# Residual rows of an attention and mixture-of-experts layer: added by an accumulating DMA in the last stage, the output projection copied out by ACT

## Chip, cores and metric

The kernel runs on one core of one Trainium2 chip. The metric is the device time of one execution in microseconds (us). Engines are called PE (TensorE), DVE (VectorE), ACT (ScalarE), POOL (GpSimd) and SP (SyncE); L616 is line 616 of the kernel before.

## What is computed

The reference, cut to what matters (16 sequences of 256 tokens, width 256, so 4096 rows of 256 f32; 16 heads of 16; 16 experts, 4 for each token):

```python
x = L0_attn_hidden_states                      # (16, 256, 256) f32
xn = _layernorm(x, axis=-1)
x = x + _L0_attn_ref(xn, ...) + _L0_ffn_ref(xn, ...)

# _L0_attn_ref: causal attention with a slope bias on a compressed key/value row
return out @ w_o.T                             # the output projection

# _L0_ffn_ref
topk_w, topk_idx = jax.lax.top_k(softmax(x @ gate_w.T), 4)
shared = _silu_mul(x @ shared_gate_up.T, SI) @ shared_down.T * sigmoid(x @ shared_gate_vec.T)
return shared + sparse                         # sparse: the 4 chosen experts, weighted
```

Every output row is thus the sum of the input row `x` (the residual), the projected attention output, four weighted expert rows and a gated shared row.

## The kernel before, in words

Every engine has one instruction stream, written out by hand; engines meet at semaphores (`wait_ge`, `then_inc`) and execute in order. The program has three stages.

**Attention.** One sequence `n` takes one period of six supersteps (`s` = 0 to 5), and the functions of neighbouring sequences are interleaved by `supersteps()`: each engine walks the same list and issues what belongs to its step. The output projection of a sequence is done by PE (`projected`, end of superstep 5) into PSUM bank 7 (`BANK_X[1]`). At superstep 0 of the next period DVE's `base_rows` (L1014) reads the bank, scales it, adds the residual rows `xres` of that sequence and writes `base` in SBUF. PE's `keys` needs the same bank again and waits for `base_done`. SP stores `base` to the DRAM tensor `base_d` (L454) and then loads the residual rows of the next sequence into `xres` (L456; the first of them at L419). At superstep 0 ACT has `peaks` (L676, a small copy that PE's transposes feed), then `outputs_kept(.., 1)` (L682, a copy of attention outputs), then two `exps` (L670), and at superstep 1 `keys_hi` (L688). In every second period DVE computes `slot` (L901), where the tokens' rows go, and POOL scatters 10 and then 6 tiles of normalised rows to DRAM by indirect DMAs (L567), 128 rows each.

**Experts.** A loop over 144 tiles of 128 rows: SP loads a tile and stores its result into `y_d`, PE, ACT and DVE work in between.

**Last stage.** Eight groups of 512 tokens. The shared feed-forward layer runs on PE, ACT and DVE in 48 steps, six to a group (`shared_up`, `shared_down`; `shared_silu` L790, `shared_hi` L801; `shared_mul` L1139, `shared_lo` L1148). Beside it POOL gathers the expert rows of the group from `y_d`: 4 tiles of 4 indirect DMAs of 128 rows (L616). DVE adds them, each times its weight, to `yout` (`expert_sum`, L1157: step 3 + 6g for the first tile of group g, one tile to a step) and at step 8 + 6g adds the shared part (`tokens_out`, L1166). `yout` has three buffers. It is filled by SP from `base_d` (`base_load`, L496), for groups 0 to 2 before the expert loop, and for group g + 3 after group g has been stored (L518) and this store has landed. From group 2 on, POOL waits before the gathers of tile t of group g until DVE has added tile t of group g - 2 (`acc_done`), since `yg` has two buffers. POOL begins the gathers when all expert tiles are stored (`ys_done`).

```python
if k == 0:                                     # expert_sum, before
    dve.wait_ge(base_in[g % 3], 16 * (g // 3 + 1))
    dve.wait_ge(yg_in[g % 2 * TT + t], 64 * (g // 2 + 1))
```

Of the kernel before, what the change touches and what calls it, by code (L numbers as in the profile page):

```python
# [97 lines left out]
def build(nc, x, wall, ident, mask, auxq, auxk, iota, tri, prow, jrow, out):  # L98
    x_v = x.rearrange("(g t p) h -> g p t h", p=P, t=TT)
    xb_v = x.rearrange("(n t p) h -> n p t h", p=P, t=QT)  # L100
# [6 lines left out]
    with ExitStack() as ctx:  # L107
# [3 lines left out]
        def sem(name):  # L111
            return ctx.enter_context(nc.semaphore(name))
# [84 lines left out]
        xres, a = view(0, [QT, H])  # L197
        base, a = view(a, [QT, H])
# [93 lines left out]
        xres_in = sem("xres_in")  # L292
# [49 lines left out]
        base_in = [sem(f"base_in{i}") for i in range(3)]  # L342
        g_ps = sem("g_ps")
# [55 lines left out]
        def _(sp):  # L399
# [19 lines left out]
            sp.dma_start(xres, xb_v[0]).then_inc(xres_in, 16)  # L419
# [28 lines left out]
            for n in range(-1, B + 3):  # L448
# [3 lines left out]
                if n >= 3:  # L452
                    sp.wait_ge(base_done, n - 2)
                    sp.dma_start(base_d[n - 3].rearrange("p (t h) -> p t h", t=QT), base).then_inc(bs_done, 16)  # L454
                    if n - 2 < B:
                        sp.dma_start(xres, xb_v[n - 2]).then_inc(xres_in, 16)  # L456
# [69 lines left out]
        def _(pool):  # L526
# [83 lines left out]
            for g in range(NG):  # L610
                for t in range(TT):
# [9 lines left out]
        def _(act):  # L621
# [96 lines left out]

            for g, n, s in supersteps():
                if s == 0 and 1 <= n <= B:  # L720
                    peaks(n - 1, 1)
                if s == 3 and 0 <= n < B:
                    peaks(n, 0)
                if s == 0 and 2 <= n <= B + 1:
                    outputs_kept(n - 2, 1)
# [12 lines left out]
                for pos in range(2):  # L738
# [3 lines left out]
                    if pos == 0 and s == 0 and n % 2 == 0 and 1 <= (n + 2) // 2 < NG:  # L742
                        rows_turned_hi((n + 2) // 2, 1 if n else 0, bank[BANK_X[0]])
                if s == 1 and 0 <= n + 1 < B:
                    queries_hi(n + 1)
# [64 lines left out]
        def _(dve):  # L810
# [198 lines left out]
            def base_rows(n):  # L1009
                dve.wait_ge(xres_in, 16 * (n + 1))  # L1010
                if n >= 1:
                    dve.wait_ge(bs_done, 16 * n)
                dve.wait_ge(wo_ps, n + 1)
                V.scalar_tensor_tensor(base.rearrange("p t h -> p (t h)"), bank[BANK_X[1]][:, :], 1.0 / XW,  # L1014
                                       xres.rearrange("p t h -> p (t h)"), ALU.mult, ALU.add).then_inc(base_done, 1)

# [20 lines left out]
            for g, n, s in supersteps():  # L1037
                if s == 0 and 3 <= n <= B + 2:
                    base_rows(n - 3)
# [110 lines left out]
            def expert_sum(g, t, k):  # L1150

                if k == 0:
                    dve.wait_ge(base_in[g % 3], 16 * (g // 3 + 1))
# [537 lines left out]
```

## Time and profile before

| | us |
|---|---|
| runs, in order | 2281.05, 1088.52, 1083.91 |
| median of the three runs | 1088.52 |
| profiled execution, its own time | 1079.58 |
| its span in the trace | 1077.7 |
| PE busy / DVE busy / ACT busy / POOL busy | 819.3 / 612.7 / 455.8 / 377.8 |

The first run of the three stands far off and isn't used. The profiled execution's own time is 1.9 us more than the span of its instructions, and it is 4 to 9 us faster than the other two runs. Of the span, attention with the start takes about the first 510 us, the experts go from there to about 828 us, and the last stage takes the rest. A row of the trace has its start in us, its length in us, the engine, the line, the operation and its tiles, a count, and in square brackets how long the engine was idle before it and what ended this. "remote" and "another core or an unknown queue" are releasers that the profile can't name; "issue" is idle time with no visible wait. A group of instructions read by line has the duration in ns as min/median/max.

### The profile page before, as it was taken

The page shows a single profiled execution, that of the slowest core. Times are in us where ns is not written, and L with a number is a line of the kernel's source. Part 1 is how long each engine was busy: PE and PEld are TensorE (multiplying, and loading weights), DVE is VectorE, ACT ScalarE, POOL GpSimd, SP SyncE. Part 2 cuts the span into 40 slices and gives each one's busy share as a digit, 9 for nine tenths or more (in the row PEclk, how much of TensorE's full clock was granted, in tenths as well). Part 3 has the DMA queues.
Part 4 walks back from the last instruction along what each step waited for, and adds up shares of the span by engine and source line. Part 5 has one row for each costly group of instructions (what it writes and reads, how often), then busy time and mean ns, then how long its engine had stood idle before and what let it go on. Part 6 is the DMA issues. An engine that isn't in the chain of part 4 may idle for free.

```text
span 1077.7 us, 23414 instructions
## 1 busy us (share of the span) xinstructions
PE 819.3 (76%) x7274; PEld 511.5 (47%) x7275; DVE 612.7 (57%) x1645; ACT 455.8 (42%) x1025; POOL 377.8 (35%) x448
## 2 busy tenths in 40 slices
PE   2455858586858566177799999999999619888797
PEld 2233535353535344043566666666665305544454
DVE  5554746564657446163566666666665217666567
ACT  2244645364546344054455555555554003232222
POOL 3564545445455413700600000000001764666530
PEclk9776969687889778588899999999999858999899
DMA  8553637354545434514434343344432333343321
GB/s 244 156 159 108 186 117 184 116 151 150 147 161 140 147 93 140 150 54 156 138 107 127 127 126 120 124 126 127 127 122 88 101 91 92 118 121 116 115 75 40
DMA packets 115843, 137.05 MB, mean 127 GB/s; under 512 B 12800, under 2 KB 99712, under 8 KB 115776
## 3 DMA queue, kind: packets, MB, share of 16 engines
q1 hardware_dynamic: 100944, 97.32, 30.5%
q0 software_dynamic: 13968, 38.55, 11.6%
q8 instruction: 42, 0.69, 0.3%
q10 hardware_dynamic: 864, 0.28, 0.2%
q14 instruction: 25, 0.20, 0.1%
HBM read 75.15 MB, written 60.82 MB: 126 GB/s over the span
## 4 chain that ended last, share of the span: by engine, by line
PE 56%; another core or an unknown queue 17%; DVE 10%; issue 9%; ACT 4%; DMA 3%; SPq 1%; DVEq 1%; ACTq 0%
PE bank L1192 36%; PE bank L1507 3%; PE bank L1522 3%; PE bank L1350 3%; DVE arena L987 3%; PE bank L1278 2%; PE bank L1301 2%; PE bank L1534 1%; PE bank L1535 1%; DVE arena L1157 1%; PE bank L1292 1%; DVE arena L1148 1%; DMA arena<-in_jrow 1%; ACT arena L670 1%
## 5 line engine op out<-in xcount | busy, mean ns | idle before, releaser
L1192 PE MATMUL bank<-whi,arena 128*128 (+1 forms) x1376 | 342.5, 305 | 69.4 <-issue 25.5
L616 POOL DMA_INDIRECT arena<-y_d,slot x128 | 129.4, 1011 | 375.6 <-DMA y_d<-arena 297.8
L1192 PE MATMUL bank<-wlo,arena 128*128 (+1 forms) x688 | 209.6, 305 | 0.3 <-issue 0.3
L1192 PEld LDWEIGHTS bank<-whi,arena 128*128 128x128 f16 x1376 | 140.2, 102 | 142.0 <-issue 42.4
L987 DVE TENSOR_REDUCE arena<-bank 128x2 f32<-128x512 f32 (+1 forms) x192 | 124.0, 685 | 127.8 <-remote 89.4
L670 ACT ACTIVATE arena<-bank 128x512 f32<-128x512 f32 x192 | 105.7, 592 | 163.2 <-remote 111.0
L790 ACT ACTIVATE arena<-bank 128x512 f32<-128x512 f32 (+1 forms) x48 | 28.6, 595 | 182.9 <-PE bank L1192 90.4
L1192 PE MATMUL bank<-xhi,whi 128*128 128x512 f16 (+1 forms) x272 | 98.3, 362 | 6.3 <-DVE arena L980 2.7
L1192 PE MATMUL bank<-xlo,whi 128*128 128x512 f16 (+1 forms) x272 | 98.0, 360 | 3.8 <-issue 3.5
L1192 PE MATMUL bank<-xhi,wlo 128*128 128x512 f16 (+1 forms) x272 | 97.4, 358 | 2.6 <-issue 2.5
L1278 PE MATMUL bank<-arena 62*128 62x256 f16 (+1 forms) x512 | 71.7, 269 | 33.1 <-DVE arena L987 19.5
L1139 DVE SCALAR_TENSOR_TENSOR arena<-bank,arena 128x512 f32<-128x512 f32 (+1 forms) x48 | 33.2, 691 | 109.4 <-issue 34.1
L1292 PE MATMUL bank<-arena 63*128 63x256 f16 (+1 forms) x512 | 68.8, 264 | 27.7 <-issue 18.5
L1103 DVE SCALAR_TENSOR_TENSOR arena<-bank,arena 128x256 f16<-128x256 f32 x144 | 61.1, 424 | 48.6 <-ACT arena L764 45.0
L1108 DVE SCALAR_TENSOR_TENSOR arena<-bank,arena 128x176 f32<-128x176 f32 x144 | 49.2, 342 | 59.6 <-ACT arena L768 59.6
L768 ACT ACTIVATE arena<-bank 128x176 f32<-128x176 f32 x144 | 45.7, 317 | 77.5 <-PE bank L1192 77.5
L1192 PEld LDWEIGHTS bank<-wlo,arena 128*128 128x128 f16 x688 | 69.5, 101 | 17.3 <-issue 1.1
L764 ACT ACTIVATE arena<-bank 128x256 f16<-128x256 f32 x144 | 55.0, 382 | 43.6 <-PE bank L1507 40.6
L1350 PE MATMUL bank<-arena 128*32 128x256 f32 (+1 forms) x1024 | 69.0, 358 | 5.7 <-issue 5.7
L567 POOL DMA_INDIRECT xs_d<-arena,slot x48 | 46.4, 966 | 57.4 <-DVE slot L901 43.4
L1507 PE MATMUL bank<-idf,arena 128*128 128x128 f32 x288 | 58.1, 285 | 9.7 <-DMA arena<-xs_d 4.8
L1157 DVE SCALAR_TENSOR_TENSOR arena<-arena,cw 128x256 f32<-128x256 f32 x128 | 62.1, 485 | 3.4
(181 smaller groups left out, 1435.3 us busy)
## 6 DMA issues: line engine op xcount, KB each, us to landing
arena<-xs_d SPq DMA_DIRECT2D x144, 128.0 KB, 2.0
y_d<-arena SPq DMA_DIRECT2D x144, 128.0 KB, 1.9
qk_d<-arena SPq DMA_DIRECT2D x96, 128.0 KB
arena<-qk_d SPq DMA_DIRECT2D x64, 192.0 KB
whi<-in_wall SPq DMA_DIRECT2D x8, 608.0 KB
wlo<-in_wall SPq DMA_DIRECT2D x8, 608.0 KB
arena<-in_x SPq DMA_DIRECT2D x16, 256.0 KB
base_d<-arena SPq DMA_DIRECT2D x16, 256.0 KB
```

The costliest lines, as they stand in the source:

```text
L616: nc.gpsimd.indirect_dma_start(yg[:, g % 2, t, k * H:(k + 1) * H], None, y_d, bass.IndirectOffsetOnAxis(slot[:, j:j + 1], 0))\
L670: nc.scalar.activation(prob[:, tu % 4], bank[BANK_T[tu % 2]][:, :], ACT.Exp, scale=1.0 / SC).then_inc(exp_done, 1)
L764: nc.scalar.activation(xgh[:, u % 2], bank[u % 2][:, 0:2 * P], ACT.Copy, scale=XS).then_inc(xgh_done, 1)
L987: V.tensor_reduce(nm[:, a, qt, e, i:i + len(pairs)], bank[BANK_N[gu % 2]][:, :].rearrange("p (h k) -> p h k", k=nk * P), AX_X, ALU.max, ne ...
L1103: V.scalar_tensor_tensor(xgl[:, u % 2], bank[u % 2][:, 0:2 * P], XS, xgh[:, u % 2], ALU.mult, ALU.subtract).then_inc(xgl_done, 1)
L1108: V.scalar_tensor_tensor(hx[:, u % 2, 0:I], bank[2 + u % 2][:, I:2 * I], XS / XW, sg[:, u % 2], ALU.mult, ALU.mult)
L1157: ins = V.scalar_tensor_tensor(yout[:, g % 3, t], yg[:, g % 2, t, k * H:(k + 1) * H], cw4[:, g * TT + t, k:k + 1], yout[:, g % 3, t], ALU. ...
L1192: last = mm(dst, a, b, start=start and n == 0, stop=stop and n == 3 * len(pairs) - 1, **more)
L1278: mm(bank[BANK_N[gu % 2]][:, j * w:(j + 1) * w], qT[r, n % NBUF, i, qt * P:(qt + 1) * P], kT[r, n % NBUF, i, 0:w], start=j == 0, stop=Fals ...
L1292: mm(bank[BANK_T[tu % 2]][:, j * w:(j + 1) * w], kT[r, n % NBUF, i, kt * P:(kt + 1) * P], qT[r, n % NBUF, i, kt * P:S], start=j == 0, stop ...
L1350: last = mm(o[c:c + 32, e * S + kt * P:(e + 1) * S], vst[:, (n % 2) * QT + kt, 32 * h:32 * h + 32], prob[:, tu % 4, j * w:(j + 1) * w], st ...
L1507: last = nc.tensor.transpose(bank[u % 2][:, c * P:(c + 1) * P], xg[:, u, c * P:(c + 1) * P], idf[:, :])
```

## The change

The residual rows are no longer added in attention. `base_rows` becomes a scaled copy of PSUM on ACT (one ACTIVATE of 128 x 512 instead of DVE's operation of 128 x 512), and it is ACT's first act of superstep 0, before `peaks`. ACT's `outputs_kept(.., 1)` goes behind the two `exps` of that superstep. SP no longer loads `xres` (16 transfers of 256 KB). In the last stage POOL issues, ahead of each group's gathers, one DMA of 512 KB from the input `x` that adds to `yout` (`accum_op=ALU.add`), after it has waited for that group's `base_load`; its own semaphore is `added`, and the first `expert_sum` of the group waits for this instead of `base_in`.

```diff
-        xres, a = view(0, [QT, H])
-        base, a = view(a, [QT, H])
+        base, a = view(QT * H, [QT, H])
...
             rows_in(1)
-            sp.dma_start(xres, xb_v[0]).then_inc(xres_in, 16)
...
                     sp.dma_start(base_d[n - 3].rearrange("p (t h) -> p t h", t=QT), base).then_inc(bs_done, 16)
-                    if n - 2 < B:
-                        sp.dma_start(xres, xb_v[n - 2]).then_inc(xres_in, 16)
...
             for g in range(NG):
+                pool.wait_ge(base_in[g % 3], 16 * (g // 3 + 1))
+                nc.gpsimd.dma_start(yout[:, g % 3], x_v[g], accum_op=ALU.add).then_inc(added[g % 3], 16)
                 for t in range(TT):
                     if g >= 2:
                         pool.wait_ge(acc_done[t], (g - 1) * TOPK)
...
+            def base_rows(n):
+                act.wait_ge(wo_ps, n + 1)
+                if n >= 1:
+                    act.wait_ge(bs_done, 16 * n)
+                nc.scalar.activation(base.rearrange("p t h -> p (t h)"), bank[BANK_X[1]][:, :], ACT.Copy, scale=1.0 / XW)\
+                  .then_inc(base_done, 1)
+
             for g, n, s in supersteps():
+                if s == 0 and 3 <= n <= B + 2:
+                    base_rows(n - 3)
                 if s == 0 and 1 <= n <= B:
                     peaks(n - 1, 1)
                 if s == 3 and 0 <= n < B:
                     peaks(n, 0)
-                if s == 0 and 2 <= n <= B + 1:
-                    outputs_kept(n - 2, 1)
...
+                if s == 0 and 2 <= n <= B + 1:
+                    outputs_kept(n - 2, 1)
...
-            def base_rows(n):
-                dve.wait_ge(xres_in, 16 * (n + 1))
-                if n >= 1:
-                    dve.wait_ge(bs_done, 16 * n)
-                dve.wait_ge(wo_ps, n + 1)
-                V.scalar_tensor_tensor(base.rearrange("p t h -> p (t h)"), bank[BANK_X[1]][:, :], 1.0 / XW,
-                                       xres.rearrange("p t h -> p (t h)"), ALU.mult, ALU.add).then_inc(base_done, 1)
...
                 if k == 0:
-                    dve.wait_ge(base_in[g % 3], 16 * (g // 3 + 1))
+                    dve.wait_ge(added[g % 3], 16 * (g // 3 + 1))
                     dve.wait_ge(yg_in[g % 2 * TT + t], 64 * (g // 2 + 1))
```

In a period of attention, ACT's stream before, from the end of superstep 5 to `queries_hi` (L643 is `weights_pair`, L676 `peaks`, L682 `outputs_kept`, L670 `exps`, L688 `keys_hi`):

```order
L638 ACTIVATE wlo<-wlo 128x1216
L643 COPY whi<-wlo 64x256
L676 COPY arena<-bank 8x256
L682 ACTIVATE arena<-bank 128x512
L670 ACTIVATE arena<-bank 128x512 x2
L688 ACTIVATE arena<-bank 128x512
L670 ACTIVATE arena<-bank 128x512 x2
L694 ACTIVATE arena<-bank 128x512
```

The same place in the changed kernel, where L635 and L640 are the weights, L720 is `base_rows`, L673 `peaks`, L667 `exps`, L679 `outputs_kept` and L685 `keys_hi`:

```order
L635 ACTIVATE wlo<-wlo 128x1216
L640 COPY whi<-wlo 64x256
L720 ACTIVATE arena<-bank 128x512
L673 COPY arena<-bank 8x256
L667 ACTIVATE arena<-bank 128x512 x2
L679 ACTIVATE arena<-bank 128x512
L685 ACTIVATE arena<-bank 128x512
L667 ACTIVATE arena<-bank 128x512 x2
L691 ACTIVATE arena<-bank 128x512
```

The projection's copy has come in ahead of `peaks`, and L682 (now L679) has moved behind two `exps`, right ahead of `keys_hi`.

POOL's stream in the last stage before: after the last correction of `slot`, all 128 gathers are one row.

```order
L602 TENSOR_SCALAR arena<-arena 128x128
L603 TENSOR_TENSOR arena<-arena 128x128
L606 CAST slot<-arena 128x128
L616 DMA arena<-y_d,slot 128x256 x128
L107 UNCONDITIONAL_BRANCH
```

And of the changed kernel, the same place with the first three of its eight groups (L607 is the accumulating DMA, L613 the gathers):

```order
L597 TENSOR_SCALAR arena<-arena 128x128
L598 TENSOR_TENSOR arena<-arena 128x128
L601 CAST slot<-arena 128x128
L607 DMA arena<-in_x 128x4x256
L613 DMA arena<-y_d,slot 128x256 x16
L607 DMA arena<-in_x 128x4x256
L613 DMA arena<-y_d,slot 128x256 x16
L607 DMA arena<-in_x 128x4x256
L613 DMA arena<-y_d,slot 128x256 x16
```

A direct DMA of 128 x 4 rows of 256 elements now stands ahead of every 16 gathers, in the same queue.

## Rows read from the trace of the kernel before

**Rows 1.** The page's chain by engine, then two stretches: attention and last stage.

```profile
PE 56%; another core or an unknown queue 17%; DVE 10%; issue 9%; ACT 4%; DMA 3%; SPq 1%; DVEq 1%; ACTq 0%
...
110.00:450.00 340.00, 231.72 (x3034) 142.49 (x3033) 189.55 (x499) 157.33 (x298) 166.43 (x201) 0.81 0.51 145
...
870.00:1077.00 207.00, 166.17 (x946) 92.50 (x946) 123.98 (x239) 53.99 (x95) 98.62 (x97) 0.90 0.32 96
```

**Rows 2.** Timeline of POOL, ACT, DVE and PE: the first gathers of the last stage.

```profile
829.95 1.08 POOL L616 DMA_INDIRECT arena<-y_d,slot  x1 [297.79 <-DMA y_d<-arena]
...
880.18 0.94 POOL L616 DMA_INDIRECT arena<-y_d,slot  x1 [0.30 <-issue]
...
880.73 0.59 ACT L790 ACTIVATE arena<-bank 64x512 f32<-64x512 f32 x1 [33.95 <-remote]
...
881.35 0.69 DVE L1139 SCALAR_TENSOR_TENSOR arena<-bank,arena 64x512 f32<-64x512 f32 x1 [26.75 <-issue]
...
882.70 0.40 PE L1192 MATMUL bank<-whi,arena 128*128 128x256 f16 x1 [18.20 <-issue]
```

**Rows 3.** Timeline of POOL and ACT at the end of ten scatters in attention.

```profile
268.40 0.96 POOL L567 DMA_INDIRECT xs_d<-arena,slot  x1 [0.30 <-issue]
...
264.58 0.60 ACT L670 ACTIVATE arena<-bank 128x512 f32<-128x512 f32 x1 [6.84 <-remote]
271.73 0.36 ACT L676 COPY arena<-bank 8x256 f16<-8x256 f16 x1 [3.20 <-remote]
```

**Rows 4.** Timeline of POOL: the first gather of groups 3 to 7, then the last.

```profile
906.74 0.94 POOL L616 DMA_INDIRECT arena<-y_d,slot  x1 [5.13 <-DVE arena L1157]
...
933.92 0.94 POOL L616 DMA_INDIRECT arena<-y_d,slot  x1 [5.46 <-DVE arena L1157]
...
961.04 0.94 POOL L616 DMA_INDIRECT arena<-y_d,slot  x1 [6.05 <-DVE arena L1157]
...
988.18 0.94 POOL L616 DMA_INDIRECT arena<-y_d,slot  x1 [6.13 <-DVE arena L1157]
...
1015.88 0.95 POOL L616 DMA_INDIRECT arena<-y_d,slot  x1 [7.30 <-DVE arena L1157]
...
1036.17 0.94 POOL L616 DMA_INDIRECT arena<-y_d,slot  x1 [0.30 <-issue]
```

**Rows 5.** Timeline of DVE: its first operation after the last gather.

```profile
1039.55 0.69 DVE L1139 SCALAR_TENSOR_TENSOR arena<-bank,arena 128x512 f32<-128x512 f32 x1 [5.79 <-ACT arena L790]
```

**Rows 6.** Timeline of DVE, then of ACT, around one copy of the projection.

```profile
227.44 0.69 DVE L1014 SCALAR_TENSOR_TENSOR arena<-bank,arena 128x512 f32<-128x512 f32 x1
228.70 1.29 DVE L987 TENSOR_REDUCE arena<-bank 128x4 f32<-128x512 f32 x2 [0.57 <-PE bank L1301]
...
227.92 0.36 ACT L676 COPY arena<-bank 8x256 f16<-8x256 f16 x1 [0.55 <-PE bank L1332]
...
228.78 1.08 ACT L670 ACTIVATE arena<-bank 128x512 f32<-128x512 f32 x2
```

**Rows 7.** Line L1014, durations in ns, and what ended DVE's idle time before it (us, times).

```profile
L1014 DVE SCALAR_TENSOR_TENSOR arena<-bank,arena x16: 691/692/693, 116.2 to 508.2; 128x512 f32<-128x512 f32 x16
...
  PE bank L1192: 10.1, 8
```

**Rows 8.** Direct DMAs of POOL: lines L531 (64 KB each) and L533 (2048 KB), issue in ns.

```profile
L531 POOL DMA_DIRECT2D arena<-in_auxk x6: 484/484/527, 2.0 to 6.8; - x6
...
L533 POOL DMA_DIRECT2D xs_d<-arena x1: 1213/1213/1213, 7.3 to 7.3; - x1
```

**Rows 9.** Line L496 (`base_load`, 512 KB): landing, then its issues for groups 3 to 7.

```profile
DMA to landing us min/median/max: 3.6/4.9/6.1
...
905.18 0.37 SPq L496 DMA_DIRECT2D arena<-base_d  x1
...
927.51 0.37 SPq L496 DMA_DIRECT2D arena<-base_d  x1
...
954.96 0.37 SPq L496 DMA_DIRECT2D arena<-base_d  x1
...
984.01 0.37 SPq L496 DMA_DIRECT2D arena<-base_d  x1
...
1015.41 0.37 SPq L496 DMA_DIRECT2D arena<-base_d  x1
```

More of the change, by code:

```diff
@@ L99, in build @@
     x_v = x.rearrange("(g t p) h -> g p t h", p=P, t=TT)
-    xb_v = x.rearrange("(n t p) h -> n p t h", p=P, t=QT)
     out_v = out.rearrange("(g t p) h -> g p t h", p=P, t=TT)
@@ L291, in build @@
         aux_in = sem("aux_in")
-        xres_in = sem("xres_in")
         c_ps = sem("c_ps")
@@ L342, in build @@
         base_in = [sem(f"base_in{i}") for i in range(3)]
+        added = [sem(f"added{i}") for i in range(3)]
         g_ps = sem("g_ps")
@@ L1037, in _ @@
             for g, n, s in supersteps():
-                if s == 0 and 3 <= n <= B + 2:
-                    base_rows(n - 3)
                 if s == 1 and 0 <= n + 1 < B:
```

## The prediction

> **What bounds the kernel now.** I read the page's chain first, then the stretches, then the timeline of each engine where the change acts. The chain puts 56% of the span on PE, 17% on "another core or an unknown queue" and 9% on "issue" [rows 1]. So a quarter of the path is time in which an engine that has work isn't working. In the last stage PE is busy 166 of 207 us, DVE 124, POOL 99 [rows 1]: by shares nobody but PE counts. The timeline says otherwise. POOL issues the first 40 gathers without a pause, from 829.95 to 880.18 us, 50.23 / 39 = 1.29 us apart. ACT, DVE and PE, each idle for 18 to 34 us by then with "remote" or "issue" as its releaser, start again at 880.73, 881.35 and 882.70, with the last gather [rows 2]. The same stands in attention: ten scatters end at 268.40 + 0.96, ACT has two idle times of 6.84 and 3.20 us beside and just behind them and is on again at 271.73 [rows 3]. I don't know what holds the engines; what the rows show is that they come back when POOL's run of indirect DMAs ends.
>
> Once this is seen, the later groups read as one loop. POOL's first gathers of groups 3 to 7 start at 906.74, 933.92, 961.04, 988.18 and 1015.88, some 27 us apart, each time released by DVE's sum for the group two before [rows 4]. Sixteen gathers take 15 x 1.29 + 0.95 = 20.3 us, or a little more; the last one starts at 1036.17, and DVE goes on at 1039.55 [rows 4, 5]. Some 2 to 3 us after a run's end DVE is working, it makes the sum, POOL starts the next run. So the last stage runs at POOL's pace, though POOL is busy less than half of it: what makes a run longer, or start later, is paid in full.
>
> In attention the place of the change is quiet. DVE's `base_rows` ends at 228.13, and the reduction behind it still waits 0.57 us for PE [rows 6]. In 8 of its 16 executions DVE had waited for PE before it [rows 7].
>
> **Attention: DVE loses 16 operations, ACT gains 16.** 16 x 0.692 = 11.1 us go from DVE [rows 7]. Since DVE waits for PE right behind the operation [rows 6], DVE would only wait 0.69 us longer, and I take nothing for it. ACT gets 16 copies of the same size; two of its activations of 128 x 512 take 1.08 us [rows 6], so 0.6 each at most, 16 x 0.6 = 9.6 us. At superstep 0 ACT is idle 0.55 us before `peaks` [rows 6]. The copy fits into this but for some 0.05 us. `outputs_kept`, moved behind the `exps`, makes `keys_hi` about 0.5 us later, and DVE's `keys_lo` with it; the reduction behind that has PE's wait of the next superstep to hide in. I take zero. The bounds are -11 us (all of DVE's time had been on the path) and +10 us (all of ACT's is). If ACT's slack is gone, late next are the `exps` and PE's key scores behind them.
>
> **Attention: 16 loads of 256 KB go from SP's queue.** Nobody is seen to wait for them: what ended DVE's idle time before `base_rows` was PE, not a transfer [rows 7]. Zero for the steady part. At the start the load competes with the first rows and weights: half of a 512 KB transfer that lands in 4.9 us [rows 9] bounds this gain at 2.5 us. I take zero.
>
> **Last stage: eight accumulating DMAs, on POOL.** What counts is how long POOL is held. The nearest rows are its direct DMAs, 0.484 us for 64 KB and 1.213 us for 2048 KB [rows 8]; between them by size, 512 KB give 0.484 + 0.729 x 448 / 1984 = 0.65 us. With the 0.30 us that POOL leaves between two DMAs [rows 2], 0.95 us each. The bounds: 0.48 us (the smallest row), or the pace of the gathers: one gather has 128 rows and takes 1.29 us, the new DMA has 512 rows, so 5.15 us, if its descriptors are made like theirs. I take 0.95, as a direct DMA is nearest to a direct DMA.
>
> The first run of 40 gathers gets three of them (groups 0, 1 and 2, whose `base_load` landed before the expert loop): 3 x 0.95 = 2.9 us later for ACT, DVE and PE.
>
> From group 3 on, POOL also waits for `base_load` of the same group. Behind this wait in POOL's queue stand the group's 16 gathers, for which DVE waits. The load is issued when the group three before has been stored, and lands 4.9 us later [rows 9]. First gather then at issue + 4.9 + 0.95:
> - group 3: 905.18 + 5.85 = 911.03 against 906.74, 4.3 us later;
> - group 4: 933.36 against 933.92, hidden, by 0.6 us;
> - group 5: 960.81 against 961.04, hidden, by 0.2 us;
> - group 6: 989.86 against 988.18, 1.7 us later;
> - group 7: 1021.26 against 1015.88, 5.4 us later [rows 4, 9].
>
> Delays inherited from earlier groups shift both sides alike or leave more room, so I add these: 2.9 + 4.3 + 1.7 + 5.4 = 14.3 us.
>
> Low end, 0.48 us for the DMA and 3.6 for the landing [rows 9]: 1.4 + 2.5 + 0 + 3.6 = 7.5 us. High end with 5.15 us and 4.9: 15.5 us in the first run, 8.5 at group 3, 4.0 at group 5, 1.9 more at group 6 (the load's issue doesn't inherit all), 9.6 at group 7, 39.5 us in all.
>
> The Trainium skill ("DMA: Bandwidth & Descriptors", section "Anatomy of one DMA — SWDGE (gpsimd) path") gives a DMA of this path 2.0 us and its bytes over 436 GB/s, 3.2 us for 512 KB as an estimate from that page. The trace has 4.9 us for a load of this size on SP's queue, and its fastest is 3.6 [rows 9]. By the page's figure the three exposed waits would be 1.7 us shorter each, 5 us less in all; the sum goes by the row.
>
> Whether the transfer's data comes late matters for group 0 only. DVE's first sum follows soon after the first gathers, and if adding takes the DMA engines a few us more than a copy, this falls into the long idle time of [rows 2].
>
> **Sum.** 1079.6 + 14.3 = 1093.9 us, against the profiled execution's own time. The two ordinary runs of before are 4 and 9 us slower than that execution, and the median is 1088.5; put onto the median the sum is 1102.8. I forecast between the two, 1098 us. About 2% either way (22 us) is what a measurement of this kernel can tell from no change, so this counts as no change, on its slow side.
>
> **Rivals.**
> 1. *Slower: the new DMA costs POOL as much as four gathers.* Place: the first run and groups 3, 5, 6 and 7; price as above 39.5 us, so 1098 - 14.3 + 39.5 = 1123 us. It decides from an issue of about 2.3 us each on, where the sum passes 22 us. For it: 512 rows with an addition, written by the same engine as the gathers. Against it: 2048 rows went out in 1.21 us [rows 8]. The same page of the Trainium skill says in that section that many descriptors can be emitted before their number shows in the cost; the 1.21 us row agrees.
> 2. *Nothing changes: the bytes only move.* 4 MB of input are read late instead of early, POOL's 0.95 us and the waits vanish in the 5 to 7 us that it is idle before each group [rows 4], and the engines' idle times end by something else than POOL. Time 1098 - 14.3 = 1084 us. For it: groups 4 and 5 are hidden even by my sum. Against it: [rows 2], three engines back within 2 us. The Trainium skill's section "Issuing engines are not separate DMA queues" on that page would have it so: all queues end on the same 16 DMA engines, and another issuer saves only its issue time.
> 3. *Faster: attention was short of DVE and of DMA.* All 11.1 us of DVE's time count, the loads of 256 KB had lengthened the stalls at the scatters by up to 2.5 us in each of eight double periods (20 us), and the last stage hides its part: 1084 - 31 = 1053 us. For it: stalls are a quarter of the chain [rows 1]. Against it: DVE's wait behind the operation [rows 6], and stalls whose end goes with POOL's count of scatters, which stays [rows 3].
>
> **How the numbers follow.** The forecast has 0.5 (its own range 1086 to 1108), rival 1 has 0.2, rival 2 has 0.17, rival 3 has 0.13. Nearly all of rival 1, and the forecast's upper edge, is slower by over 2% (0.24); most of rival 3 is faster (0.12); the rest is within (0.64). The range goes from 1070, where it meets a part of rival 3, to 1123, the whole of rival 1.
>
> **What would show it.** POOL's accumulating DMA at 0.5 to 1.2 us each; the first idle time of ACT, DVE and PE ending some 3 us later after the start of the gathers, still together with POOL's last gather of the run; first gathers of groups 3 and 7 released by a transfer, not by DVE's sum; attention's length within 5 us of before, with DVE waiting longer for PE at superstep 0. The prediction is wrong if the new DMA takes POOL several us, if engines work on through POOL's run, or if attention moves by more than 10 us.

## The result, and the profile after

| | before | changed |
|---|---|---|
| median, us (ten runs each) | 1082.28 | 1101.43 |
| lowest to highest, us | 1076.32 to 2281.05 | 1094.78 to 1111.94 |
| profiled execution, its own time / span | 1079.58 / 1077.7 | 1098.94 / 1097.1 |

The ratio is 1.0176, with an interval from 1.0142 to 1.0211: some 19 us slower, which is about the bound of what counts as no change. A ratio keeps only the runs near each kernel's fastest; where a kernel's own runs spread wider than that, the median of all its runs stands beside the ratio.

Two stretches say where the time came from. First the windows of the changed kernel (start:end, length, then busy us of PE, its weight loads, DVE, ACT and POOL, the granted clock, DMA share and GB/s): attention, and the last stage from POOL's first DMA to the end.

```profile
110.00:450.00 340.00, 236.23 (x3058) 144.55 (x3057) 184.01 (x492) 167.50 (x318) 158.88 (x194) 0.81 0.47 133
836.53:1097.10 260.57, 196.31 (x1063) 107.84 (x1060) 133.64 (x256) 58.89 (x103) 140.32 (x136) 0.87 0.41 107
```

The last stage of the kernel before, in the same view:

```profile
829.95:1077.70 247.75, 189.87 (x1062) 104.37 (x1060) 133.54 (x256) 58.45 (x103) 129.40 (x128) 0.88 0.32 96
```

The stage got 260.57 - 247.75 = 12.8 us longer, and it began 836.53 - 829.95 = 6.6 us later; together 19.4 us. The 6.6 us aren't shown to be the change's: in the profile of experiment 2 below, whose attention is that of before, POOL reaches this point at 836.7 us too. POOL's busy time grew by 10.9 us (eight DMAs of 1.42). PE's grew by 6.4 us too, at a granted clock of 0.87 instead of 0.88; the sum had no term for that, and I can't say whether it is cause or consequence. In attention ACT is busy 10.2 us more than in [rows 1], DVE 5.5 us less, and DMA share and rate have fallen: the moved work is visible there, part by part.

The chain of the changed kernel, by engine, hardly differs from [rows 1]:

```profile
PE 55%; another core or an unknown queue 18%; DVE 9%; issue 8%; ACT 5%; DMA 3%; DVEq 0%; SPq 0%; ACTq 0%
```

Next POOL's accumulating DMA (now L607) by line: count, ns as min/median/max, first and last start. Under it stands what ended POOL's idle time before it (us, times).

```profile
L607 POOL DMA_DIRECT2D arena<-in_x x8: 1415/1420/1473, 836.5 to 1031.8; - x8
...
  DMA arena<-base_d: 32.5, 4
```

It holds POOL for 1.42 us, more than twice the 0.65 us that I took (with the gap of 0.30 us behind it, 1.72 against 0.95). Four of the five late ones wait for `base_load`. The timeline of POOL, for the first of the DMAs and then at groups 3 to 7 (L613 are the gathers; these answer to [rows 4]):

```profile
836.53 1.44 POOL L607 DMA_DIRECT2D arena<-in_x  x1 [291.50 <-DMA y_d<-arena]
...
917.57 1.42 POOL L607 DMA_DIRECT2D arena<-in_x  x1 [15.12 <-DMA arena<-base_d]
919.29 1.36 POOL L613 DMA_INDIRECT arena<-y_d,slot  x1 [0.30 <-issue]
...
943.65 1.42 POOL L607 DMA_DIRECT2D arena<-in_x  x1 [2.59 <-issue]
946.64 1.06 POOL L613 DMA_INDIRECT arena<-y_d,slot  x1 [1.58 <-DVE arena L1153]
...
971.78 1.42 POOL L607 DMA_DIRECT2D arena<-in_x  x1 [4.13 <-DMA arena<-base_d]
973.50 1.58 POOL L613 DMA_INDIRECT arena<-y_d,slot  x1 [0.30 <-issue]
...
998.11 1.42 POOL L607 DMA_DIRECT2D arena<-in_x  x1 [3.29 <-DMA arena<-base_d]
1001.23 1.04 POOL L613 DMA_INDIRECT arena<-y_d,slot  x1 [1.70 <-DVE arena L1153]
...
1031.77 1.42 POOL L607 DMA_DIRECT2D arena<-in_x  x1 [9.92 <-DMA arena<-base_d]
1033.48 1.05 POOL L613 DMA_INDIRECT arena<-y_d,slot  x1 [0.30 <-issue]
```

The issue of `base_load` for group 3 and for group 7 stands at 913.44 and 1027.15 us, against 905.18 and 1015.41 in [rows 9]:

```profile
913.44 0.37 SPq L491 DMA_DIRECT2D arena<-base_d  x1
...
1027.15 0.37 SPq L491 DMA_DIRECT2D arena<-base_d  x1
```

From issue to the add is 4.1 and 4.6 us, and the gather follows 1.72 us after the add's start. The first gather comes straight behind the add in groups 3, 5 and 7; in groups 4 and 6 it waits once more, for DVE's sum (1.58 and 1.70 us). Measured from each stage's own start, the first gather of group g is late by:

| group | 3 | 4 | 5 | 6 | 7 | end |
|---|---|---|---|---|---|---|
| predicted, summed up | 7.2 | 7.2 | 7.2 | 8.9 | 14.3 | 14.3 |
| measured | 6.0 | 6.1 | 5.9 | 6.5 | 11.0 | 12.8 |

(Group 3: 919.29 - 836.53 = 82.76, against 906.74 - 829.95 = 76.79 in [rows 4].) The two large steps lie where they were predicted, at groups 3 and 7, and the sizes are near.

What isn't as predicted is the first run. POOL issues 48 gathers and three adds without a pause, and the three engines don't come back together at its end. First POOL, then DVE and ACT (L1135 is `shared_mul`, L796 `shared_silu`) in the changed kernel:

```profile
880.78 1.46 POOL L607 DMA_DIRECT2D arena<-in_x  x1
...
901.50 0.95 POOL L613 DMA_INDIRECT arena<-y_d,slot  x1 [0.30 <-issue]
...
883.67 0.69 DVE L1135 SCALAR_TENSOR_TENSOR arena<-bank,arena 128x512 f32<-128x512 f32 x1 [13.19 <-remote]
...
906.14 0.69 DVE L1135 SCALAR_TENSOR_TENSOR arena<-bank,arena 128x512 f32<-128x512 f32 x1 [19.20 <-remote]
...
906.25 0.60 ACT L796 ACTIVATE arena<-bank 128x512 f32<-128x512 f32 x1 [6.76 <-remote]
```

DVE is back at 883.67, in the middle of the run and behind the third add (and twice before that, at 858.14 and 867.24), and again at 906.14, 3.7 us behind the last gather. ACT comes back inside the run too, twice with gathers on both sides and no add within 2 us:

```profile
877.97 0.60 ACT L796 ACTIVATE arena<-bank 128x512 f32<-128x512 f32 x1 [10.25 <-remote]
...
898.37 0.60 ACT L796 ACTIVATE arena<-bank 128x512 f32<-128x512 f32 x1 [18.51 <-remote]
```

So an add in the queue isn't needed for a stall to end. And the kernel before has such ends inside its own run of 40 gathers (829.95 to 880.18), ahead of the long stall of [rows 2]:

```profile
845.66 0.60 ACT L790 ACTIVATE arena<-bank 128x512 f32<-128x512 f32 x1 [6.48 <-remote]
...
851.35 0.69 DVE L1139 SCALAR_TENSOR_TENSOR arena<-bank,arena 128x512 f32<-128x512 f32 x1 [8.69 <-remote]
```

What holds the engines, and for how long, is what most experiments below are about.

### The profile page after: what moved, and what is told of

The parts are those of the page before. It is cut to its first block, busy times and chain, and to the rows that moved or that the text cites. A ratio compares the mean times of both kernels' runs of the same rounds, so it can differ in the third digit from the quotient of the medians.

```text
span 1097.1 us, 23406 instructions
## 1 busy us (share of the span) xinstructions
PE 830.7 (76%) x7274; PEld 515.0 (47%) x7275; DVE 604.9 (55%) x1629; ACT 464.9 (42%) x1041; POOL 389.5 (36%) x456
## 4 chain that ended last, share of the span: by engine, by line
PE 55%; another core or an unknown queue 18%; DVE 9%; issue 8%; ACT 5%; DMA 3%; DVEq 0%; SPq 0%; ACTq 0%
PE bank L1188 36%; PE bank L1503 3%; PE bank L1518 3%; PE bank L1346 3%; DVE arena L993 2%; PE bank L1274 2%; PE bank L1297 2%; PE bank L1531 1%; PE bank L1530 1%; PE bank L1288 1%; DMA arena<-in_jrow 1%; DVE arena L1144 1%; DVE arena L1153 1%; ACT arena L667 1%
## 5 line engine op out<-in xcount | busy, mean ns | idle before, releaser
L993 DVE TENSOR_REDUCE arena<-bank 128x2 f32<-128x512 f32 (+1 forms) x192 | 124.1, 685 | 138.9 <-remote 86.4
L667 ACT ACTIVATE arena<-bank 128x512 f32<-128x512 f32 x192 | 105.4, 593 | 164.2 <-remote 108.6
L613 POOL DMA_INDIRECT arena<-y_d,slot x128 | 128.9, 1007 | 41.6 <-issue 38.4
L607 POOL DMA_DIRECT2D arena<-in_x x8 | 11.5, 1432 | 326.6 <-DMA y_d<-arena 291.5
L796 ACT ACTIVATE arena<-bank 128x512 f32<-128x512 f32 (+1 forms) x48 | 28.6, 595 | 195.1 <-remote 102.8
L1135 DVE SCALAR_TENSOR_TENSOR arena<-bank,arena 128x512 f32<-128x512 f32 (+1 forms) x48 | 33.2, 692 | 122.5 <-remote 48.3
L1346 PE MATMUL bank<-arena 128*32 128x256 f32 (+1 forms) x1024 | 71.9, 370 | 4.7 <-issue 4.7
```

Of the source, the lines that this page charges most:

```text
L613: nc.gpsimd.indirect_dma_start(yg[:, g % 2, t, k * H:(k + 1) * H], None, y_d, bass.IndirectOffsetOnAxis(slot[:, j:j + 1], 0))\
L667: nc.scalar.activation(prob[:, tu % 4], bank[BANK_T[tu % 2]][:, :], ACT.Exp, scale=1.0 / SC).then_inc(exp_done, 1)
L993: V.tensor_reduce(nm[:, a, qt, e, i:i + len(pairs)], bank[BANK_N[gu % 2]][:, :].rearrange("p (h k) -> p h k", k=nk * P), AX_X, ALU.max, ne ...
L1346: last = mm(o[c:c + 32, e * S + kt * P:(e + 1) * S], vst[:, (n % 2) * QT + kt, 32 * h:32 * h + 32], prob[:, tu % 4, j * w:(j + 1) * w], st ...
```

## The experiments

Every ratio is to the kernel before, timed beside it on the same chip. Its own median differed from session to session, so times of different sessions can't be set side by side, and single profiles hardly: the kernels whose last stage is that of before have it 247.75 us (before), 247.9 (experiment 11), 250.8 (experiment 7) and 257.15 us long (experiment 1). The first four experiments ran together (before: median 1094.58, 28 runs).

**1. The attention part alone.** The changed kernel without its adds; the residual rows are left out of the result.

```diff
-                pool.wait_ge(base_in[g % 3], 16 * (g // 3 + 1))
-                nc.gpsimd.dma_start(yout[:, g % 3], x_v[g], accum_op=ALU.add).then_inc(added[g % 3], 16)
...
-                    dve.wait_ge(added[g % 3], 16 * (g // 3 + 1))
+                    dve.wait_ge(base_in[g % 3], 16 * (g // 3 + 1))
```

> The attention part of the change alone: projection copied by ACT, no loads of the residual rows, and no accumulating DMAs, so the residual rows are left out of the output. Theory A (my sum: attention is neutral, all of the loss is the last stage's): ratio to before 0.997 to 1.003. Rival B (the 6.6 us by which the changed kernel's profile reaches its first gather later belong to the attention part): ratio 1.004 to 1.008, +4 to +9 us. Rival C (DVE was short of time): 0.99 or below.

Measured: 1097.94 us, ratio 1.0039 [1.0006, 1.0072]. The interval excludes a gain and fits neither theory alone. Attention costs about 0.4%, some 4 us, which was priced at nothing.

**2. The last stage's part alone.** The kernel before with the eight adds; the residual rows are then added twice.

```diff
             for g in range(NG):
+                pool.wait_ge(base_in[g % 3], 16 * (g // 3 + 1))
+                nc.gpsimd.dma_start(yout[:, g % 3], x_v[g], accum_op=ALU.add).then_inc(added[g % 3], 16)
...
-                    dve.wait_ge(base_in[g % 3], 16 * (g // 3 + 1))
+                    dve.wait_ge(added[g % 3], 16 * (g // 3 + 1))
```

> The last stage's part alone, on the kernel before: attention as before, with the residual rows added by DVE, and the eight accumulating DMAs besides, so the residual rows are in the output twice. Theory A: the whole change, +14 to +19 us, ratio 1.013 to 1.018. Rival B: +10 to +14 us, ratio 1.009 to 1.013, since attention has the rest. If the two parts are independent, e1 and e2 add up to the change's 1.0176.

Measured: 1102.86 us, ratio 1.0093 [1.0061, 1.0125], 10 us. This is rival B's range at its lower edge, and theory A's 1.013 to 1.018 lies above the interval. The stage carries the larger part. The adds by line, in this kernel:

```profile
L613 POOL DMA_DIRECT2D arena<-in_x x8: 1415/1448/1467, 836.7 to 1040.7; - x8
...
  DMA arena<-base_d: 33.4, 3
```

1.0039 x 1.0093 = 1.013, below the 1.0176 of the whole, which was measured in another session. The intervals overlap (1.0067 to 1.0198 if both ends are taken at once); a rest of up to 0.5% may be the parts' joint effect, and stays open.

**3. The first three adds ahead of the wait for the expert tiles.** They then run during the experts, and POOL's first run holds gathers alone.

```diff
+            for g in range(3):
+                add_rows(g)
             for u in range(U):
                 pool.wait_ge(ys_done[u], 16 * SLOT_TILES // U + 16)
...
+                if g >= 3:
+                    add_rows(g)
```

> The changed kernel with the accumulating DMAs of groups 0, 1 and 2 issued before POOL waits for the experts' tiles, some 290 us earlier, where POOL is idle. Theory A (POOL's run of gathers is on the path as long as it is): 3 x 1.72 us = 5 us faster than the changed kernel, ratio to before 1.013. Rival D (the first run's length doesn't matter, only the waits of groups 3, 6 and 7 do): same as the changed kernel, 1.016 to 1.019.

Measured: 1108.06 us over six runs, ratio 1.0106 [1.0051, 1.016]. Too wide to tell the theories apart: it reaches from under a third of the change's cost to nine tenths of it.

**4. All adds off the front of the gathers.** The first three as in 3, the others behind their group's gathers.

```diff
+            for g in range(3):
+                add_rows(g)
...
-                pool.wait_ge(base_in[g % 3], 16 * (g // 3 + 1))
-                nc.gpsimd.dma_start(yout[:, g % 3], x_v[g], accum_op=ALU.add).then_inc(added[g % 3], 16)
                 for t in range(TT):
...
+                if g >= 3:
+                    add_rows(g)
```

> As the last one, and each accumulating DMA of groups 3 to 7 behind its group's gathers in POOL's queue, so that no gather waits for base_load. Theory A: of the stage's 13 us the waits' 4 + 5 us and the first run's 5 us go; what is left is 5 x 1.72 us where an engine waits for POOL's run, at most 8 us, less where the run's end is not waited for: ratio to before 1.003 to 1.009. Rival E (the accumulating transfers themselves slow the stage by their traffic): stays at 1.013 or above.

Measured: 1100.14 us, ratio 1.0041 [1.0007, 1.0075], as the first theory had it and the same as attention alone. In its profile no add waits for `base_load`, and its last stage (from the first gather at 838.07 to the end of the span at 1090.5) has 252.4 us. That is less than the changed kernel's 260.57, but also less than the 257.15 of experiment 1 with no adds at all, so this length proves little. The times say more: within their intervals, all that the stage loses comes from where the adds stand in POOL's queue. Whether their waits or their place in the first run count for more isn't separated. Their landing, by line:

```profile
L604 POOL DMA_DIRECT2D arena<-in_x x8: 1439/1456/2378, 545.3 to 1049.6; - x8
...
DMA to landing us min/median/max: 6.0/9.4/12.7
```

The next four ran together (before: median 1085.66, 17 runs).

**5. The kernel before with a shorter first run.** POOL waits for the sum of the group before, not of the one before that. The run of 40 gathers falls apart into 20, 12 and 16.

```diff
-                    if g >= 2:
-                        pool.wait_ge(acc_done[t], (g - 1) * TOPK)
+                    if g >= 1:
+                        pool.wait_ge(acc_done[t], g * TOPK)
```

> The kernel before, with POOL's gathers of tile t of group g held until DVE has added tile t of group g - 1 (before: g - 2, and no wait for group 1), so that the first run of 40 gathers is cut into runs of 16 and less. Theory A (engines come back when POOL's run ends): the first stall, 50 us long with some 30 us of idle time, ends after 16 gathers, at about 20 us; 10 to 25 us faster than before, ratio 0.98 to 0.99. Rival F (the idle time comes from something that the engines lack at this place of the program, whatever POOL does): same time, 0.997 to 1.003, with the idle time in the same place. Rival G (later gathers make DVE wait for their data): slower.

Measured: 1073.55 us, ratio 0.9883 [0.985, 0.9916]. A wait was added, not a byte or an instruction removed, and 1.2% went. Its POOL timeline, then DVE's, at the first break:

```profile
855.91 0.95 POOL L616 DMA_INDIRECT arena<-y_d,slot  x1 [0.30 <-issue]
862.07 1.27 POOL L616 DMA_INDIRECT arena<-y_d,slot  x1 [5.21 <-DVE arena L1157]
...
858.55 0.69 DVE L1139 SCALAR_TENSOR_TENSOR arena<-bank,arena 128x512 f32<-128x512 f32 x1 [13.78 <-remote]
```

DVE is back 1.7 us behind the gather that ends the run. The same two steps of ACT as in the kernel before (6.48 us at 845.66, 33.95 at 880.73) now have

```profile
852.83 0.60 ACT L790 ACTIVATE arena<-bank 128x512 f32<-128x512 f32 x1 [12.12 <-remote]
...
860.07 0.59 ACT L790 ACTIVATE arena<-bank 64x512 f32<-64x512 f32 x1 [6.13 <-remote]
```

The first of them is longer and still ends inside the run, 4 us before it is over; the long one has shrunk from 34 to 6 us. The run's length governs the long stall, not each stall. Rival F, the same idle time in the same place whatever POOL does, fell.

**6. The same DMA without the addition.** It overwrites the attention output, which is thus missing from the result.

```diff
-                nc.gpsimd.dma_start(yout[:, g % 3], x_v[g], accum_op=ALU.add).then_inc(added[g % 3], 16)
+                nc.gpsimd.dma_start(yout[:, g % 3], x_v[g]).then_inc(added[g % 3], 16)
```

> The changed kernel with the eight DMAs of the last stage as plain copies (no accumulation: the attention output is overwritten by the residual rows and left out). Theory A (only POOL's hold and the waits count): same as the changed kernel, POOL's issue 1.4 us each as before. Rival H (adding in the DMA engines costs): over 3 us faster than the changed kernel, or a shorter issue by half.

Measured: 1100.27 us, ratio 1.012 [1.0099, 1.0142]. The row by line:

```profile
L607 POOL DMA_DIRECT2D arena<-in_x x8: 795/796/895, 836.6 to 1030.2; - x8
```

0.80 us against 1.42: the addition costs POOL 0.62 us each, so theory A's 1.4 us for a plain copy fell. The prediction's 0.65 was near the plain DMA and missed the rest. Eight times 0.62 is 5 us, about the 0.5% by which this ratio lies below the change's, though the two intervals only touch.

**7. The order of ACT's work alone.** The kernel before with `outputs_kept(.., 1)` behind the two `exps`.

```diff
-                if s == 0 and 2 <= n <= B + 1:
-                    outputs_kept(n - 2, 1)
...
+                if s == 0 and 2 <= n <= B + 1:
+                    outputs_kept(n - 2, 1)
                 if s == 1 and 0 <= n + 1 < B:
                     queries_hi(n + 1)
```

> The kernel before, with ACT's outputs_kept behind the two exps of superstep 0 as its only change. If the attention part's 0.4% (4 us) come from this later step, because keys_hi and keys_lo are 0.5 us later: ratio 1.003 to 1.005. If they come from the copy on ACT: 0.998 to 1.002.

Measured: 1087.99 us, ratio 1.0012 [0.9983, 1.0041]. No effect that can be seen, but the interval reaches 1.0041, as much as all that attention lost, so the order isn't excluded as its cause.

**8. Each add cut in four of 128 KB.** It was meant to lengthen POOL's hold in the changed kernel.

```diff
-                nc.gpsimd.dma_start(yout[:, g % 3], x_v[g], accum_op=ALU.add).then_inc(added[g % 3], 16)
+                for t in range(TT):
+                    nc.gpsimd.dma_start(yout[:, g % 3, t], x_v[g][:, t], accum_op=ALU.add).then_inc(added[g % 3], 16)
...
-                    dve.wait_ge(added[g % 3], 16 * (g // 3 + 1))
+                    dve.wait_ge(added[g % 3], 64 * (g // 3 + 1))
```

> The changed kernel with each accumulating DMA of 512 KB cut into four of 128 KB, one for a tile. Theory A (POOL's hold counts): each four cost POOL 4 x (0.5 to 1.0 + 0.3) us instead of 1.72, some 3 us more, three times in the first run, and once where groups 3, 6 and 7 start late: 12 to 20 us slower than the changed kernel, ratio to before 1.025 to 1.035. Rival (the bytes count, not POOL's instructions): same as the changed kernel.

Measured: the opposite. The six runs are 1064.45, 1070.35, 1073.01, 1084.22, 1084.54 and 1085.86 us, median 1078.61; the ratio of those near the fastest is 0.9819 [0.9782, 0.9855], the median of all over that of before 0.994. My theory, which had 1.025 to 1.035, fell: even the slowest of the six is about as fast as the kernel before. The rival, no change from the changed kernel, fell with it. POOL, ACT and DVE of this kernel's timeline at the second group's adds:

```profile
863.04 3.75 POOL L608 DMA_DIRECT2D arena<-in_x  x4
867.09 1.48 POOL L614 DMA_INDIRECT arena<-y_d,slot  x1 [0.30 <-issue]
...
865.71 0.59 ACT L797 ACTIVATE arena<-bank 64x512 f32<-64x512 f32 x1 [11.69 <-remote]
...
866.33 0.69 DVE L1136 SCALAR_TENSOR_TENSOR arena<-bank,arena 64x512 f32<-64x512 f32 x1 [7.86 <-ACT arena L797]
```

POOL doesn't rest here: it issues DMAs without a pause until 1039. But between two gathers lie 4.1 us of direct DMAs, and ACT and DVE come back inside them. The theory left was that a stall hangs on an unbroken run of *indirect* DMAs, whatever fills the break.

The next three ran together, to try that (before: median 1082.29, 11 runs). They fill the break with memsets of a tile of zeros, each behind the one before:

```diff
+            def pause(n, zeros):
...
+                for _ in range(n):
+                    rested += 1
+                    link(pool, rest, 0, nc.gpsimd.memset(ztile, 0.0), rested)
```

**9. Nine memsets behind each group's gathers in the kernel before.**

> The kernel before, with a pause of POOL of some 3.7 us (nine small memsets, each waiting for the one before) behind each group's 16 gathers; nothing else changes. New theory J, from the run with four adds (there POOL's direct DMAs, 3.7 us in a row, stand between the gathers, and DVE and ACT come back within them): what holds the other engines is an unbroken run of indirect DMAs, and a break of about 3.7 us sets them free whatever fills it. Then the first stall of before breaks up at some 20 us, and this kernel is 8 to 20 us faster than before, ratio 0.982 to 0.993, though POOL does more. Rival K (POOL's hold costs, as I predicted): 3.7 us later in the first run twice and no gain, ratio 1.003 to 1.01.

Measured: eight runs, 1048.56 to 1085.6 us, median 1072.3. The three fastest give 0.9712 [0.9675, 0.9749], the median of all gives 0.991, and the profiled execution (1080.51 us) shows no gain. It speaks for the theory in some runs and for nothing in others; which of the two an execution gets I can't tell.

**10. Six memsets behind each add in the changed kernel.**

> The changed kernel with a pause of some 2.3 us (six such memsets) behind each accumulating DMA, so that the break in the gathers is as long as with four adds, with one DMA of 512 KB. Theory J: as fast as with four adds, ratio to before 0.98 to 0.99, some 30 us faster than the changed kernel. Rival L (the size of the single DMAs decides, 128 KB against 512 KB): no faster than the changed kernel, 1.01 to 1.025.

Measured: six runs, 1061.05 to 1096.65 us, median 1079.65, 0.998 of before, with no interval; the changed kernel's lowest run was 1094.78 in its own session. That lies between theory J's 0.98 to 0.99 and rival L's 1.01 to 1.025, so neither range was met. Still, more work on POOL seems to have made the changed kernel (1.0176 in its session) faster, though less than theory J had it, and the four adds' being small isn't needed for a gain. POOL at one break of this kernel, and the landing of the adds by line:

```profile
911.03 1.46 POOL L617 DMA_DIRECT2D arena<-in_x  x1
911.86 2.82 POOL L531 MEMSET arena<- 128x256 f32 x6
915.10 1.20 POOL L624 DMA_INDIRECT arena<-y_d,slot  x1 [0.42 <-POOL arena L531]
...
DMA to landing us min/median/max: 6.3/6.3/6.4
```

**11. Six memsets in the middle of each ten scatters of attention.** The last stage is that of before.

```diff
                 for j in js:
+                    if len(js) == FIRST_SCATTERS and j == FIRST_SCATTERS // 2:
+                        pause(6, 16)
```

> The kernel before, with a pause of POOL of some 2.3 us in the middle of each run of ten scatters in attention (eight runs); the last stage as before. Theory J: each such run had held ACT, DVE and PE for 8 to 12 us, the break lets them work for part of it: 10 to 30 us faster, ratio 0.972 to 0.99. Rival M (in attention the engines come back only when the scatters are over): 8 x 2.3 us slower, ratio 1.01 to 1.017.

Measured: 1050.01 us (1044.6 to 1056.85, six runs close together), ratio 0.9712 [0.9678, 0.9745]. The clearest result. POOL at one such pause, then ACT:

```profile
242.67 0.98 POOL L579 DMA_INDIRECT xs_d<-arena,slot  x1 [4.94 <-DVE slot L913]
...
247.76 0.96 POOL L579 DMA_INDIRECT xs_d<-arena,slot  x1 [0.30 <-issue]
248.72 2.19 POOL L536 MEMSET arena<- 128x256 f32 x6
251.19 0.96 POOL L579 DMA_INDIRECT xs_d<-arena,slot  x1 [0.28 <-POOL arena L536]
...
250.27 1.08 ACT L682 ACTIVATE arena<-bank 128x512 f32<-128x512 f32 x2 [6.86 <-remote]
...
256.24 0.66 ACT L713 ACTIVATE arena<-bank 128x256 f32<-128x256 f32 x2 [1.19 <-issue]
```

Set it beside the kernel before, whose ten scatters began at 257.00 us. There ACT's first idle time ended at 264.58 [rows 3], 7.6 us after the run's start; here at 250.27, also 7.6 us after. In this period the pause doesn't shorten the first stall. It does away with most of the second: before, DVE sat idle once more over the second half of the run,

```profile
270.92 0.26 DVE L1002 RECIPROCAL arena<-bank 128x16 f32<-128x16 f32 x1 [5.37 <-remote]
```

and ACT its 3.20 us [rows 3]; with the pause ACT's longest idle time while the second five go out is the 1.19 us above, and DVE's longest there is 2.75 us, which ends behind them. The other runs of ten between 90 and 325 us say the same of DVE and more of ACT: DVE's second idle time is 5.4 to 6.1 us before and 2.7 to 3.5 with the pause, and ACT's first ends 9.0 to 11.0 us after the run's start before and 7.6 us with the pause. The last stage begins at 800.27 us, 29.7 us earlier, 3.7 us for each of eight such runs, and is as long as before: 1048.2 - 800.27 = 247.9 us against 247.75.

**12. Experiments 5 and 11 together** (before beside it: 1088.95, ten runs).

> The kernel before with the two edits that had helped, the pause in the middle of each run of ten scatters and the gathers held for the group before. If theory J is right the two act on different stages and multiply: 0.9712 x 0.9883 = 0.960, +-0.005, some 43 us faster than before. If they had only moved one lucky alignment of the program, the sum is not reached: 0.965 to 0.98.

Measured: 1041.9 us, ratio 0.9529 [0.947, 0.9587]. The product of the parts, 0.9883 x 0.9712 = 0.960, lies just above this interval, so they add up or a little better, and the rival of one lucky alignment (0.965 to 0.98) fell. It beats both kernels; against the changed one, across sessions, the quotient 0.9529 / 1.0176 gives 0.936.

## Why the prediction came out as it did

**The time.** 1098 us with 1070 to 1123 was given, 1101.43 came; against the profiled execution's own time the sum was 1093.9, and 1098.94 came. Two differences lie in this: by these two profiles the stage cost 12.8 us instead of 14.3, and what lies before it 6.6 instead of nothing. That the sum came near is in part luck: a term too small and a landing taken too long cancelled, as the next two points show.

**The accumulating DMA's hold on POOL: mis-sized.** Taken 0.65 + 0.30 = 0.95 us, measured 1.42 + 0.30 = 1.72. The interpolation by bytes in [rows 8] was fair for a plain DMA (0.80 us, experiment 6); the addition adds 0.62. Both lie inside the bounds, and far from rival 1, which needed 2.3 us each; but 1.42 us is outside the 0.5 to 1.2 that the prediction asked for as a sign of being right. The rule of the Trainium skill weighed there ("DMA: Bandwidth & Descriptors", "Anatomy of one DMA — SWDGE (gpsimd) path"), that many descriptors go out before their number is felt, agrees with plain DMAs here only loosely: 0.48 us for 64 KB [rows 8], 0.80 for 512 KB, 1.21 for 2048 KB [rows 8].

**Where the waits come: right for groups 3, 4 and 7, not for 5 and 6.** The first gathers of groups 3 and 7 follow the transfer, group 4's is hidden. Group 6 was to follow it too and cost 1.7 us; its add did wait for the load (3.29 us), but its gather then waited for DVE's sum, and 0.6 us was added. The load landed in 3.8 us (median) instead of 4.9, which gave back what the dearer DMA took; the prediction had no reason for that. Group 5's load was taken as hidden by 0.2 us; POOL waited 4.13 us for it, yet its first gather was no later than group 4's by the table above. The first run passed on less than 2.9 us: the load for group 3 was issued 76.91 us after the stage's start instead of 75.23, 1.7 us. Experiment 4 agrees: with the adds moved away the cost is that of attention alone, within the intervals. The two bounds of the sum have slips of their own: the low end leaves out the gap of 0.30 us, and the high end leaves out group 4, which the same working puts 3.6 us late.

**"What makes a run longer is paid in full", with engines back only at the run's end: failed.** This was the base of the argument, and as put it is wrong; engines working on through POOL's run was also one of the prediction's own signs of being wrong, and it came. The right part is that the length of a run of indirect DMAs governs the long stall (experiment 5). But a run of ten scatters holds two stalls, the first of which ends in its middle (experiment 11; ACT's 264.58 us in [rows 3] is such an end already), in both kernels ACT and DVE come back inside the first run of gathers, and POOL held for *longer* between gathers makes the kernel faster (experiments 8 and 10). Breaks of 1.7 us, the change's own, brought no gain; breaks of 4.1 us went with a gain in some or all runs, 2.5 us between scatters with a clear one. The length needed isn't settled, and differs by place.

**Attention at nothing: mis-sized.** The local reading held: at this period (L993 at 230.64 us) DVE waits 1.20 us for PE before its reduction instead of 0.57 [rows 6]. ACT's lines show what the reading of one superstep left out, that ACT waited for PE before the copy in ten of sixteen cases:

```profile
L720 ACT ACTIVATE arena<-bank x16: 597/597/598, 122.7 to 519.4; 128x512 f32<-128x512 f32 x16
...
  PE bank L1188: 18.2, 10
```

The 18.2 us stand ahead of `peaks` and the `exps` in ACT's queue, where DVE had waited 10.1 us in eight cases [rows 7]. Experiment 1 gives 0.4%, with an interval from 0.06 to 0.72%. Whether it is this wait, the copy's own 0.6 us, the later `outputs_kept` or the loads that are gone wasn't separated.

**The rivals.** Rival 1 fell, as the DMA held POOL for 1.42 us. Rival 2, that only bytes move, is excluded by experiments 2 and 4: where the adds stand in the queue matters. The Trainium skill's section "Issuing engines are not separate DMA queues" (same page, cited with rival 2) is not touched by this: the bytes were the same in both, and what differed was POOL's wait ahead of its gathers, which is no matter of bandwidth. The share of the DMA engines says little here, as it rose from 0.32 to 0.41 in the changed kernel's slower stage and to 0.47 in that of experiment 8, which had 232.5 us. Rival 3, a faster attention, fell with experiment 1.

## What to carry to other kernels

When several engines stand still with no named releaser beside a run of POOL's indirect DMAs, count the run and try a break in it: a memset or an earlier wait is cheap, and the two together were worth more here (4.7%) than the change studied. A DMA put ahead of gathers in the same queue brings its own wait along, and all behind it pay; put it behind them, where its landing is still early enough. Don't price the stall from one place: in this case the ends of the stalls inside the run stood in the trace of before, and reading only the last one gave the wrong rule. Judge such an edit by many runs, as some breaks helped in half of the executions only.

## What the hardware showed unasked

- Five scatters in a row, 1.27 us apart, went with one stall of PE, ACT and DVE of 4 to 7 us; ten in a row went with a second one, 5.4 to 6.1 us on DVE, which 2.5 us without an indirect DMA after the fifth shortened.
- The stall begins at PE's signals, which the argument above overlooks. In every trace kept here, each idle time of ACT or DVE over 1.5 us that ends with "remote" is a wait for a semaphore that only PE raises (63 of them, 373.7 us in sum, in the kernel before). The long stall of [rows 2] shows how late it comes: ACT's activation at 880.73 us waits by the program for `g_ps`, and PE's matmul that raises it stands in the trace 35 us earlier:

```profile
845.44 0.38 PE L1192 MATMUL bank<-xhi,wlo 128*128 128x512 f16 x1
```

DVE then waits for ACT, and PE's own 18.20 us are a wait for DVE. No gather's data is waited for in this chain. So one late signal, not three engines held at once, makes this stall; whether PE's work ended late or only its signal came late, and how POOL's indirect DMAs bring that about, isn't shown.
- The DMA share doesn't explain the stalls: over the last stage it was 0.32 before, 0.34 and 0.47 in faster kernels and 0.41 in the slower changed one. The stage's granted clock went with the stalls: 0.87 in the changed kernel and 0.88 before; of experiment 8 and of experiment 12 the last stage has 0.91:

```profile
838.70:1071.20 232.50, 191.56 (x1063) 105.58 (x1060) 133.88 (x256) 58.61 (x103) 161.71 (x160) 0.91 0.47 120
...
803.20:1041.00 237.80, 189.33 (x1062) 104.11 (x1060) 133.34 (x256) 58.70 (x103) 128.75 (x128) 0.91 0.34 100
```

- An accumulating DMA of 512 KB landed after 6.3 us in experiment 10 and after 9.4 us (median) in experiment 4, a plain load of this size on SP's queue after 3.8 us (median; 4.9 in the kernel before). The estimate of 3.2 us from the Trainium skill ("DMA: Bandwidth & Descriptors", "Anatomy of one DMA — SWDGE (gpsimd) path"), which is for a DMA on POOL's path, is below all of them.
- Experiments 8 to 10 had runs up to 3.5% apart on one chip, where the kernel before beside them stayed within 1.1%. Why is open.
